# Second attention of a two-layer kernel: maxima turned and split at other tiles, units six tiles ahead, reciprocal in eight pieces, one unit on each side of P.V

### What does this kernel compute?

```python
qk = x @ W_qk; q, k = jnp.split(qk, 2, axis=-1); v = x @ W_v
# heads: q, k (b, 8, n, 64), v (b, 8, n, 32)
dots = jnp.einsum('bhid,bhjd->bhij', q, k) * SCALE
dist = jnp.clip(seq[None, :] - seq[:, None], -10, 10) + 10
attn = jax.nn.softmax(dots + conv[:, dist], axis=-1)
out = jnp.einsum('bhij,bhjd->bhid', attn, v)
return out.transpose(0, 2, 1, 3).reshape(b, n, 256) @ W_out + b_out
```

### What does the change do?

- `LAG` goes from 5 to 6: 12 units of the next step run ahead of the loop, and the last units of a step run at tile 9 (before: 10).
- TensorE's tile is now: scores of the first pair, scores of the second pair, one unit, P.V, one unit (before: first pair, unit, second pair, unit, P.V). At tile 0, where the sums follow P.V, one unit runs, and the left-over one is made up between the pairs of tile 2. VectorE follows the same order, with both band corrections ahead of the units.
- The maxima are turned at tile 12, ahead of its unit (before: tile 13, after P.V). Of the three parts, the high one stays at tile 13 of ScalarE's order and the middle one at tile 14; the rest and the low part stay at tiles 13 and 14 of VectorE's order but stand ahead of the units. The far bias and the negated maxima are made at tile 11 (before: 12).
- The reciprocal is taken in eight pieces of 64 columns at tiles 2 to 9 (before: four of 128 at tiles 2 to 5), and the output is multiplied at tile 10 (before: 6).

```diff
--- before.py
+++ after.py
@@ -1556,7 +1556,8 @@
     NCH = T // CHUNK
     NU = NP * 4 * NCH
     NV = 6
-    LAG = 5
+    LAG = 6
+    PIECES = 8
     LK, LQ = BW + P - 1, WIDE + P - 1
     NQ = 3
     ONE = 32
@@ -1766,7 +1767,7 @@
             def copy_sums(s):
                 act.wait_ge(sums_ready, s + 1)
                 if s > 0:
-                    act.wait_ge(turned, s * 4)
+                    act.wait_ge(turned, s * PIECES)
                 act.activation(sums_sb[:], max_ps[:, 0, :], ACT.Copy).then_inc(sums_copied, 1)
 
             def far_maxima(s):
@@ -1810,9 +1811,9 @@
                     if s + 1 < NSTEP:
                         if J == LAST_UNIT + 2:
                             far_maxima(s + 1)
-                        if J == LAST_UNIT + 3:
+                        if J == LAST_UNIT + 4:
                             high_maxima(s + 1)
-                        if J == LAST_UNIT + 4:
+                        if J == LAST_UNIT + 5:
                             mid_maxima(s + 1)
             copy_sums(NSTEP - 1)
 
@@ -1914,22 +1915,25 @@
                             if (s + 1) % 4 == 0:
                                 pe.wait_ge(k_loaded[(w + 1) % 2], ((w + 1) // 2 + 1) * 2 * 16)
                         scores(*following, 0)
-                    more = late + more
-                    if more and (J != 1 or s == 0):
-                        max_unit(*more.pop(0))
-                    if following[0] < NSTEP:
+                        if J > 1:
+                            for u in late:
+                                max_unit(*u)
+                            late = []
                         scores(*following, 1)
-                    if more and (J > 0 or s == 0):
-                        max_unit(*more.pop(0))
+                    if J == LAST_UNIT + 3 and s + 1 < NSTEP:
+                        turn_maxima(s + 1)
+                    more, late = late + more, []
+                    if more:
+                        max_unit(*more[0])
                     product(s, J)
                     if J == 0 and s > 0:
 
                         sums(s - 1)
-                    elif J < 3 and more:
-                        max_unit(*more.pop(0))
-                    late = more
-                    if J == LAST_UNIT + 3 and s + 1 < NSTEP:
-                        turn_maxima(s + 1)
+                        late = more[1:]
+                    else:
+                        if len(more) > 1:
+                            max_unit(*more[1])
+                        late = more[2:]
             sums(NSTEP - 1)
 
         @block.vector
@@ -1978,14 +1982,14 @@
 
             def turn_over(s, piece):
 
-                cols = slice(piece * P, (piece + 1) * P)
+                cols = slice(piece * CHUNK // PIECES, (piece + 1) * CHUNK // PIECES)
                 dve.wait_ge(sums_copied, s + 1)
                 if s > 0:
                     dve.wait_ge(y_done, s)
                 dve.reciprocal(recip[:, cols], sums_sb[:, cols]).then_inc(turned, 1)
 
             def outputs(s):
-                dve.wait_ge(turned, s * 4 + 4)
+                dve.wait_ge(turned, (s + 1) * PIECES)
                 dve.wait_ge(pv_done, s + 1)
                 if s > 1:
                     dve.wait_ge(y_stored[s % 2], s // 2 * 16)
@@ -2017,30 +2021,30 @@
                 for J in range(NT):
                     more = units(s, J)
                     following = (s, J + 1) if J + 1 < NT else (s + 1, 0)
-                    more = late + more
-                    if following[0] < NSTEP and near(*following):
-                        band(*following, 0)
-                    if more and (J != 1 or s == 0):
-                        max_unit(*more.pop(0))
-                    if following[0] < NSTEP and near(*following):
-                        band(*following, 1)
-                    if more and (J > 0 or s == 0):
-                        max_unit(*more.pop(0))
-                    if (J > 0 or s == 0) and J < 3 and more:
-                        max_unit(*more.pop(0))
-                    late = more
-                    if s > 0 and 2 <= J < 6:
+                    for p in range(NP):
+                        if following[0] < NSTEP and near(*following):
+                            band(*following, p)
+                        if p == 0 and J > 1:
+                            for u in late:
+                                max_unit(*u)
+                            late = []
+                    if J == LAST_UNIT + 4 and s + 1 < NSTEP:
+                        rest_maxima(s + 1)
+                    if J == LAST_UNIT + 5 and s + 1 < NSTEP:
+                        low_maxima(s + 1)
+                    more, late = late + more, []
+                    now = 1 if J == 0 and s > 0 else 2
+                    for u in more[:now]:
+                        max_unit(*u)
+                    late = more[now:]
+                    if s > 0 and 2 <= J < 2 + PIECES:
                         turn_over(s - 1, J - 2)
-                    if s > 0 and J == 6:
+                    if s > 0 and J == 2 + PIECES:
                         outputs(s - 1)
                     if s + 1 < NSTEP:
                         if J == LAST_UNIT + 2:
                             neg_maxima(s + 1)
-                        if J == LAST_UNIT + 3:
-                            rest_maxima(s + 1)
-                        if J == LAST_UNIT + 4:
-                            low_maxima(s + 1)
-            for piece in range(4):
+            for piece in range(PIECES):
                 turn_over(NSTEP - 1, piece)
             outputs(NSTEP - 1)
 
```

### Where does the old version spend its time?

How to read it: one execution, slowest core, us unless ns; L and a number is a source line. 1 busy time by engine, 2 the same in 40 slices (tenths; PEclk the granted TensorE clock), 3 DMA queues, 4 the chain that set the end, 5 groups by cost and what they waited for, 6 DMA issues and landing times. The chain is left out here.

```text
span 5598.0 us, 64212 instructions
## 1 busy us (share of the span) xinstructions
PE 4061.2 (73%) x20677; PEld 1754.7 (31%) x20677; DVE 3225.1 (58%) x7311; ACT 2265.9 (40%) x3096; POOL 2077.6 (37%) x1287
## 2 busy tenths in 40 slices
PE   4424767747677637777867778758969999999997
PEld 2212545634464511111211112234222222222223
DVE  4413686937677656667746768534245555555551
ACT  1005353544344314463735445624214344343433
POOL 0020101021120233353534334501018777787775
PEclk9666798976899856787867778879989999999998
DMA  4640202021121233232042241028230110101002
GB/s 166 209 161 33 87 21 103 24 112 51 67 99 44 113 78 81 78 87 73 11 103 68 56 121 24 25 101 276 81 123 10 33 42 20 48 12 33 20 5 96
DMA packets 250152, 418.97 MB, mean 75 GB/s; under 512 B 37440, under 2 KB 186428, under 8 KB 238704
## 3 DMA queue, kind: packets, MB, share of 16 engines
q1 hardware_dynamic: 223456, 279.24, 16.4%
q0 software_dynamic: 24752, 135.43, 6.7%
q10 hardware_dynamic: 1632, 0.39, 0.0%
HBM read 255.85 MB, written 158.55 MB: 74 GB/s over the span
## 5 line engine op out<-in xcount | busy, mean ns | idle before, releaser
L1762 POOL TENSOR_TENSOR a_total<-a_total,a_probs 128x1024 f32<-128x1024 f32 x416 | 969.8, 2356 | 176.0 <-ACT a_probs L1807 175.0
L1079 POOL TENSOR_TENSOR a_probs<-a_probs,a_FFT 128x1024 f32<-128x1024 f32 (+1 forms) x320 | 653.6, 2043 | 930.9 <-ACT a_probs L1144 930.1
L1278 DVE CUSTOM_DVE_ANT_0 a_trash<-a_max_ps,a_FF 128x512 f32<-128x512 f32 (+3 forms) x1280 | 733.2, 607 | 211.1 <-PE a_max_ps L1183 181.2
L1807 ACT ACTIVATE a_probs<-a_t_ps 128x1024 f32<-128x1024 f32 x512 | 522.3, 1023 | 694.2 <-PE a_t_ps L1863 417.4
L1183 PE MATMUL a_max_ps<-a_kg,a_qg 96*128 96x512 bf16 (+3 forms) x1280 | 525.9, 450 | 292.8 <-DVE a_part_max L1278 176.6
L1963 DVE TENSOR_REDUCE a_part_max<-a_max_ps 128x2 f32<-128x1024 f32 x363 | 444.9, 1226 | 320.5 <-PE a_max_ps L1840 318.7
L814 PE MATMUL e_count_ps<-s_FFT,ident_bf 128*128 128x256 bf16 (+1 forms) x2976 | 428.9, 295 | 232.1 <-DVE s_FFT L883 232.1
L1858 PE MATMUL a_t_ps<-a_qg,a_kg 64*128 64x512 f32 x2048 | 550.1, 614 | 25.4 <-ACT a_probs L1807 22.8
L1163 ACT ACTIVATE a_probs<-a_probs 128x2048 f32<-128x2048 f32 (+1 forms) x320 | 527.8, 1650 | 26.8 <-ACT a_nmT L1136 22.7
L1204 PE MATMUL a_t_ps<-a_qg,a_kg 99*128 99x512 bf16 (+3 forms) x1280 | 415.6, 428 | 108.6 <-DMA a_qg<-a_nmT 96.6
L1325 DVE TENSOR_TENSOR a_probs<-a_t_ps,a_FFT 128x1024 f32<-128x1024 f32 (+1 forms) x320 | 339.6, 1061 | 259.4 <-PE a_t_ps L1204 259.1
(11 more groups left out here) (291 smaller groups left out, 5349.3 us busy)
## 6 DMA issues: line engine op xcount, KB each, us to landing
a_qg<-QS SPq DMA_DIRECT2D x32, 384.0 KB, 9.6
a_kg<-KS SPq DMA_DIRECT2D x8, 1536.0 KB, 9.4
a_vg<-V SPq DMA_DIRECT2D x12, 1024.0 KB, 13.5
a_kg<-KS SPq DMA_DIRECT2D x8, 1152.0 KB, 10.9
XT<-l_ln_xt SPq DMA_DIRECT2D x16, 512.0 KB, 2.6
p_xt<-XT POOLq DMA_DIRECT2D x16, 512.0 KB, 4.2
V<-p_v SPq DMA_DIRECT2D x8, 1024.0 KB, 6.0
QA<-p_full SPq DMA_DIRECT2D x32, 256.0 KB
```

The lines of the kernel that those rows point to most:

```text
L1079: pool.tensor_tensor(out, out, FFT[:, J:J + 1, c0:CHUNK].broadcast_to([P, 2, CHUNK - c0]), ALU.subtract).then_inc(t_added[1], 1)
L1278: dve.tensor_tensor_reduce(trash[:, k % 2, 0:w], max_ps[:, k % 2, 0:w], FF[:, t, ch * CHUNK:ch * CHUNK + w], 1.0, -BIG, ALU.subtract, ALU.max,
L1762: pool.tensor_tensor(total[:, s % 2, hs], before, probs[:, n % 3, hs], ALU.add).then_inc(added, 1)
L1807: act.activation(probs[:, n % 3, hs, :], t_ps[:, hs, :], ACT.Exp).then_inc(exp_done, 1)
```

### How long did it take before?

| | |
|---|---|
| time, median of 3 | 5603.07 us (5600.94 to 5610.25) |
| profiled execution: time, span | 5599.66 us, 5598.0 us |
| P.V of the second attention, first and last start | 4188.7 and 5537.6 us |
| 4776 to 4860 us: PE, DVE, ACT, POOL busy | 75.92, 45.36, 34.32, 62.37 us of 84 |
| PE's granted clock in that stretch | 1.00 |

### What was predicted before the run?

TensorE's order of work and waits, busy some 76 of every 84 us, bound the second attention's main loop. Waits -37, order -2 and units ahead of the loop +3 gave -36 us, so 5567 us, range 5555 to 5583.

### Faster or slower?

The kernel now needs 1.1% less time.

The kernel after takes 5543.37 us (median of 4 runs, 5531.42 to 5554.05) against 5606.42 us for the kernel before run beside it: a ratio of 0.9888, 95% interval 0.9864 to 0.9913, or 49 to 76 us less. The forecast was 5567 us with a lowest case of 5555 us. It had the direction right and the size too small.

A forecast was written before the change was run, and what follows sets the result against it.

The forecast's parts named there:

- lowest case of 5555 us: Whole kernel: lower end of the forecast range 5555 to 5583 us around 5567; faster was given a chance of 0.9.
- The two waits: TensorE, end of each step: waits for ScalarE and bias rows vanish, about 2.3 us, refill near 2.5; 35 to 37.5 us.
- The order within the tile: TensorE's tile, both score groups back to back: 5.05 us as in tile 1 against 5.06, some 2 us at most.
- 37 less 3: Second attention: 37 us gained from the vanished waits, about 3 us given back for two more units before the loop.
- P.V covers the wait for a reduction: TensorE's tile: P.V covers a reduction as well as scores did, so the 61.0 us of such waits stay.
- Eight pieces or four: Reciprocal in the second attention: smaller reciprocals run in slack; eight pieces at the end cost 0.3 us.
- The two units ahead of the loop: Before the second attention's loop: two more units run there and cost about 3 us.
- The loss feared from both bias corrections ahead of the units on VectorE: Rival: bands or the unit behind P.V cost 0.3 us in 240 tiles, 72 us, giving 5638; slower had 0.04.

### Why was the prediction right in direction and too small?

The kernel before took 5606.42 us beside these runs and the kernel after 5543.37 us; in the traces the changed stage (the second attention, from its first unit to its last P.V) lost 56.7 us. The forecast was 36 us less. A unit here is six matmuls for the maxima of a later step with their reduction on VectorE, and P.V is the product with the values.

**Main cause.** About 40 of the 57 us come from the new places of turning and splitting the maxima, which remove two waits of TensorE at the end of each step (34.0 us in the trace of before, 18.9 for ScalarE and 15.1 for the bias rows), and 17 us from the new order within a tile. With the new places and the sixth tile but the old order, the stage lost 39.6 us (the launch 37 us, ratio 0.9933), and the step went from 87.0 to 84.3 us; putting the new order on top brought the step to 83.1 us and the stage to -56.7 us.

**The two waits: right, slightly under.** The forecast took 1.26 us for ScalarE (which stood in order behind maxima not yet turned) and 1.08 us for the bias rows that came late, with what follows a wait at most 2.5 us in 15 steps. They are two causes: with only the turning moved ahead of tile 13's second unit and five tiles kept, the kernel took 5584.45 us against 5609.44 us, and the wait for the rows stayed at 15.2 us in 14 places. Together with the sixth tile the step lost 2.7 us, not 2.5: the turning (0.28 us) fell into a gap in which TensorE waited for a reduction anyway.

**The order within the tile: wrong, and this is the step that failed.** The forecast said "some 2 us at most", because tile 1 of the kernel before already had the new order and took 5.05 us, an ordinary tile 5.06. But tile 1 begins behind the sums, which use the array in P.V's shape (128 rows, 32 columns) and not in that of scores and units (64 rows, 128 columns), and there the first scores' weights aren't loaded ahead: the group takes 1.13 us. In the steady state of the new order both score groups stand behind work of their own shape (a unit or scores), where the load runs 0.21 us ahead and each takes 1.02 us. Each tile still has both borders of P.V, but they now lie in the stretch in which TensorE waits for a reduction anyway. The tile measured 4.94 us, not 5.05, and the mean of all 2048 score matmuls fell from 614 to 593 ns (613 with the new places alone). The 0.12 us of some 12 tiles, less the 0.3 us for which the turning shows again between scores and unit and less what tile 0 loses, leave 1.1 us of a step, 17 us in all, where the forecast had 2.

**The size.** The stage lost 20.7 us more than forecast: 15 us are the order, and 5.6 us the new places (39.6 us of stage, with the units ahead of the loop paid, for 37 less 3). The other 6.3 us of the medians lie outside the changed stage and are no effect that a run here shows.

**The rest: right, but the terms depend on each other.** P.V covers the wait for a reduction nearly as well as scores do: the gap is 0.33 us at 4849.27 us in the kernel after, against 0.25, and all such waits grew from 61.0 to 69.8 us. Eight pieces or four are the same (stage 1369.0 and 1368.9 us). The two units ahead of the loop cost 2.5 us in the profiled pair, forecast 3. The loss feared from both bias corrections ahead of the units on VectorE, 0.3 us a tile, didn't come, as the tile got shorter (its price, 72 us on 5567, makes 5639 and not 5638 us). What the forecast didn't see is that the terms aren't independent: the new order alone made the launch 12 us slower (ratio 1.0027), because without P.V between tile 14's last unit and the next scores the wait for the rows grew from 15.1 to 31.9 us, and behind 12 of the 14 waits TensorE's granted clock fell to half for some 3 us (a unit of six matmuls took up to 1.49 us in place of 0.81), 1.2 to 1.8 us each time.

That it was the two score groups back to back that helped is ruled out: with a unit between them again and P.V between second scores and second unit, the tile took 4.97 us, near 4.94 and not 5.06 (the launch took 5562.46 us and the stage 4.9 us more than in the kernel after). That the change of shape is what holds a load back is read from the traces; no run changed the shape alone, so the reason of the 0.1 us at each border stays open.

### What carries over to other kernels?

A tile is best priced as stretches between the things that wait: only what lies outside a stretch that is held up anyway counts, so an operation with a costly border belongs into the stretch with slack. Before an interval of the old trace stands for the new steady state, look at what ran just ahead of it, as the first tile after a change of work isn't a steady one. When a reordering shortens a loop, look at the hand-over at its end: what travels to the next step by DMA loses that time, and may need to be sent earlier first; a wait that grows can also bring the clock down and then costs twice, so look at the granted clock behind it.

### What did the runs show of the hardware?

Four fp32 score matmuls (64 rows, 128 columns of the array) take 1.13 us behind P.V or the sums (128 rows, 32 columns) and 1.02 us behind a unit or scores, which have their own shape; in the same launch the first weight load starts 0 and 0.21 us ahead. P.V directly behind scores or a unit also costs about 0.1 us more than a unit or scores in that place (0.31 against 0.21 us from the last matmul's start to the next start), and its load starts with it. Sharing rows does not by itself hold a load back: those of the sums started 0.43 us ahead under P.V, both over all 128 rows. TensorE's granted clock was 1.00 in the steady loop of the kernels before and after, so none of this is the clock.

The clock came in where it wasn't expected. In the kernel with the new order alone TensorE waited 2.23 to 2.35 us for the bias rows at the end of 14 steps; behind 12 of these waits the granted clock of the next 4 us was 0.57 to 0.66, which cost 1.2 to 1.8 us each time on top of the wait, and behind two as long (2.23 and 2.25 us) it stayed at 1.00. The waits of 1.08 and 1.26 us in each step of the kernel before left the clock at 1.00 every time.
